# A four-layer graph network on one core: the turn back of layer 3 is moved between the groups, packed lists go through bf16 products, layer 0 gets a new order, and the last group is scaled on VectorE

### What does this kernel compute?

```python
x = _layernorm(x + _L0_gnn_ref(adj, x, attn))              # attention on x itself
x = _layernorm(x + _L1_gnn_ref(x, adj))                   # max over the neighbours
x = _layernorm(x + _L2_gnn_ref(x, adj))                   # max over the neighbours
x = _layernorm(x + _L3_gnn_ref(x, adj, W, a))             # attention on h = x @ W

# attention (layer 0: emb = x; layer 3: emb = h):
e = leaky_relu(s_src[:, None] + s_dst[None, :], 0.2)
e = where(adj > 0, e, very_low)
out = softmax(e, axis=1) @ emb
```

### What was edited?

- Layer 3: `bring_home(g)` now stands right behind the sums of its own group g, and waits for that group's normalised rows; VectorE builds the matrices of group 0 before group 0's scores and those of group g+1 at the end of its work for group g. The last group is no longer scattered; it goes through `bring_home` in two pieces, and its last half is copied out by VectorE.
- Layer 3, last group: the gathered rows are multiplied by their weights on VectorE and no more on ScalarE.
- The packed lists of neighbours, and in layers 0 and 3 the packed scores, go through TensorE in bf16: the indices as two halves, the scores as three parts (`split3`) that are added afterwards. `unpack_dst` so waits for VectorE's split, which waits for the gathers.
- Layer 0: `decode` is cut into two halves of four tiles, the sorting product starts tile by tile as its 0/1 matrices come, and the tables of steps have a new order.

```diff
--- before.py
+++ after.py
@@ -110,21 +110,21 @@
 STEPS = {0: 15, 1: 7, 2: 7, 3: 16}
 
 
-DVE_AFTER = {7: ["decode0", "classes0"], 8: ["rank0"], 9: ["index0", "lone_a0"], 10: ["turn0"], 11: ["lone_b0"], 12: ["pack0"], 14: ["lone_d0"],
-             15: ["decode1", "classes1"], 16: ["rank1"], 17: ["index1", "lone_a1"], 18: ["lone_b1", "score0"], 19: ["weigh0"], 20: ["pack1"],
-             21: ["split0"], 22: ["splitb0", "lone_d1"],
-             23: ["decode2", "classes2"], 24: ["rank2"], 25: ["index2", "lone_a2", "norm0"], 26: ["lone_b2", "turn1", "score1"],
-             27: ["weigh1"], 28: ["pack2", "split1"], 29: ["splitb1"], 30: ["lone_d2"],
-             31: ["decode3", "classes3", "rank3", "index3", "lone_a3", "norm1", "turn2", "lone_b3", "score2", "weigh2", "pack3", "turn3",
-                  "lone_d3", "split2", "splitb2", "score3", "weigh3", "norm2", "split3", "splitb3",
+DVE_AFTER = {3: ["decode_a0"], 7: ["decode_b0", "classes0"], 8: ["rank0"], 9: ["index0", "lone_a0"], 10: ["pack0", "lone_b0"],
+             11: ["decode_a1"], 12: ["turn0"], 15: ["decode_b1", "classes1", "lone_d0"], 16: ["rank1"], 17: ["index1", "lone_a1"],
+             18: ["pack1", "lone_b1"], 21: ["lone_d1", "score0", "weigh0", "decode_a2"], 22: ["split0"],
+             23: ["decode_b2", "classes2", "splitb0"], 24: ["rank2"], 25: ["index2", "lone_a2"], 26: ["pack2", "lone_b2"],
+             27: ["norm0", "turn1", "decode_a3"], 28: ["lone_d2", "score1", "weigh1"], 29: ["split1"], 30: ["splitb1"],
+             31: ["decode_b3", "classes3", "rank3", "index3", "lone_a3", "lone_b3", "pack3", "norm1", "turn2", "lone_d3", "score2", "weigh2",
+                  "turn3", "split2", "splitb2", "score3", "weigh3", "norm2", "split3", "splitb3",
                   "late_score3", "late_weigh3", "late_split3", "late_splitb3", "norm3"]}
-PE_AFTER = {9: ["places0"], 10: ["permute0"], 11: ["lone_a0"], 12: ["packs0"], 13: ["lone_c0"],
-            17: ["places1"], 18: ["permute1"], 19: ["lone_a1", "score0"], 20: ["packs1"], 21: ["weigh0"], 22: ["lone_c1"],
-            24: ["back0"], 25: ["places2"], 26: ["permute2"], 27: ["lone_a2", "score1"], 28: ["packs2", "weigh1"], 29: ["lone_c2"],
-            31: ["back1", "places3", "permute3", "lone_a3", "packs3", "score2", "weigh2", "lone_c3", "back2", "score3", "weigh3", "back3",
+PE_AFTER = {9: ["places0"], 10: ["permute0", "packs0", "lone_a0"], 13: ["lone_c0"],
+            17: ["places1"], 18: ["permute1", "packs1", "lone_a1"], 20: ["lone_c1"], 22: ["score0", "weigh0"],
+            25: ["places2"], 26: ["permute2", "packs2", "lone_a2", "back0"], 27: ["lone_c2"], 29: ["score1", "weigh1"],
+            31: ["back1", "places3", "permute3", "packs3", "lone_a3", "lone_c3", "score2", "weigh2", "back2", "score3", "weigh3", "back3",
                  "late_weigh3", "late_back3"]}
-ACT_AFTER = {14: ["lone_b0"], 21: ["lone_b1", "score0"], 23: ["split0"], 28: ["norm0"], 29: ["lone_b2", "score1"],
-             31: ["split1", "norm1", "lone_b3", "score2", "split2", "score3", "norm2", "split3", "late_score3", "late_split3", "norm3"]}
+ACT_AFTER = {13: ["lone_b0"], 20: ["lone_b1"], 24: ["score0", "split0"], 27: ["lone_b2"], 28: ["norm0"],
+             31: ["score1", "split1", "lone_b3", "norm1", "score2", "split2", "score3", "norm2", "split3", "late_score3", "late_split3", "norm3"]}
 
 
...
@@ -485,12 +491,15 @@
                     sp.dma_start(rows_in(table3, s0 + CUT, GT - CUT), h[:, s0 + CUT:s0 + GT, :]).then_inc(table_written[3], 16)
                     sp.wait_ge(h_copied, g * HALVES + 2)
                     sp.dma_start(rows_in(table3, s0, CUT), h[:, s0:s0 + CUT, :]).then_inc(table_written[3], 16)
-                for g in range(G - 1):
+                for g in range(G):
                     for j in range(HALVES):
                         t0 = g * GT + j * HT
-                        sp.wait_ge(home_copied, g * HALVES + j + 1)
+                        if g == G - 1 and j:
+                            sp.wait_ge(last_home_copied, 1)
+                        else:
+                            sp.wait_ge(home_copied, g * HALVES + j + 1)
                         sp.dma_start(out_rows[:, t0:t0 + HT, :], ranked[:, t0:t0 + HT, 0:F]).then_inc(out_written, 16)
-                sp.wait_ge(out_written, 16 * (G - 1) * HALVES)
+                sp.wait_ge(out_written, 16 * G * HALVES)
             with sp.Else():
                 for layer in range(4):
                     d = DENSE[layer]
@@ -630,19 +639,6 @@
                     pool.wait_ge(table_written[layer], 16 * G * HALVES)
                     for g in range(G):
                         gather(layer, g, table, width)
-
-                def scatter(c):
-                    s = (G - 1) * GT + c
-                    pool.indirect_dma_start(out=out, out_offset=bass.IndirectOffsetOnAxis(ap=out_index[:, c:c + 1], axis=0),
-                                            in_=record[:, s, 0:F], in_offset=None).then_inc(out_scattered, 16)
-
-                pool.wait_ge(normed_act, act_norms(3, G - 1))
-                for c in range(CUT, GT):
-                    scatter(c)
-                pool.wait_ge(normed_dve, dve_norms(3, G - 1))
-                for c in range(CUT):
-                    scatter(c)
-                pool.wait_ge(out_scattered, 16 * GT)
...
@@ -769,14 +763,13 @@
 
                 for g in range(G):
                     exponential(G + 1 + g)
-                    scale_rows(G + 1 + g)
+                    if g < G - 1:
+                        scale_rows(G + 1 + g)
                     normalise(3, g, 0, CUT, GT)
                     if g == G - 1:
                         exponential(2 * G + 1)
-                        scale_rows(2 * G + 1)
                     root(3, g, 1, 0, CUT)
-                    if g:
-                        bring_home(g - 1)
+                    bring_home(g)
...
             def permute(g):
-                pe.wait_ge(sel_made, g + 1)
-                for c in range(GT):
-                    for t in range(GT):
-                        last = mm(ps_perm[:, c, :], sel[:, t, c * P:(c + 1) * P], data[:, g * GT + t, :], start=(t == 0), stop=(t == GT - 1))
+                for t in range(GT):
+                    pe.wait_ge(sel_made, g * GT + t + 1)
+                    for c in range(GT):
+                        last = mm(ps_perm[:, c, :], sel[:, t, c * P:(c + 1) * P], data[:, g * GT + t, :],
+                                  start=(t == 0 and c == 0), stop=(t == GT - 1 and c == GT - 1))
                 last.then_inc(permuted, 1)
...
             def pack_lists(g):
+                if g == 0:
+                    pe.wait_ge(shifts_copied, 1)
                 pe.wait_ge(perm_read, g + 1)
-                into_packs(ps_pack, lambda k: index_f[:, spill_chunk(k), k:k + 1]).then_inc(pack_placed, 1)
-
-            def unpack_dst(layer, g, width):
-                pe.wait_ge(gathered_a[g], 16 * a_slots * (layer + 1))
+                for b in range(NPACK):
+                    inside = [i for i in range(NSPILL) if SPILL[i][2] == b]
+                    for i in inside:
+                        k, size, _, start = SPILL[i]
+                        d = P - size - start
+                        last = mm(ps_pack[:, 2 * b:2 * b + 2], shifts_bf[:, P + d:2 * P + d], lists_bf[:, spill_chunk(k), :, k],
+                                  start=(i == inside[0]), stop=(i == inside[-1]))
+                last.then_inc(pack_placed, 1)
+
+            def unpack_dst(layer, g):
+
+                pe.wait_ge(dst_split, (layer // 3) * G + g + 1)
                 misc_free()
-                got = gat(layer, g, width)
-                for i, (_, _, b, _) in enumerate(SPILL):
-                    last = mm(ps_dst(layer)[:, i:i + 1], to_row[:, i, :], got[:, PACK_SLOT + b, C_SDST:C_SDST + 1], start=True, stop=True)
+                for i, (_, size, b, start) in enumerate(SPILL):
+                    d = P - size - start
+                    last = mm(ps_dst(layer)[:, 3 * i:3 * i + 3], shifts_bf[:, P - d:2 * P - d], dst_parts[:, b, :], start=True, stop=True)
                 last.then_inc(dst_unpacked, 1)
...
-                def bring_home(g):
+                def bring_home(g, lo, hi):
+
                     pe.wait_ge(turn3_made, g + 1)
+                    if hi == GT:
+                        pe.wait_ge(normed_act, act_norms(3, g))
+                    if lo == 0:
+                        pe.wait_ge(normed_dve, dve_norms(3, g))
                     for j in range(HALVES):
-                        if g:
+                        if g and hi == GT:
                             pe.wait_ge(home_copied, (g - 1) * HALVES + j + 1)
-                        for i in range(HT):
-                            for c in range(GT):
+                        for c in range(hi - 1, lo - 1, -1):
+                            for i in range(HT):
```

(113 more changed lines are left out.)

5 lines of the change are left out of this document (2 added, 3 removed).

### What did one profiled run look like?

One profiled execution on the slowest core, in us unless ns is written; L12 is line 12 of the kernel. 1 busy time (PEld: TensorE's weight loads), 2 busy tenths in 40 slices (PEclk: granted clock), 3 DMA queues, 4 the chain that ended last, 5 costly groups with the idle time before them and its releaser, 6 DMA issues.

```text
span 1010.9 us, 10745 instructions
## 1 busy us (share of the span) xinstructions
PE 530.7 (53%) x3908; PEld 462.6 (46%) x3908; DVE 468.8 (46%) x1510; ACT 258.1 (26%) x410; POOL 580.6 (57%) x662
## 2 busy tenths in 40 slices
PE   2548699789488766124527003141216044686693
PEld 0215368678487756124527003131115044686693
DVE  5347763974851533466483506062442014343621
ACT  4757553642100320000000001010102023414151
POOL 4104777275373007777777377777761777777602
PEclk9868869969669777657667555555556557596877
DMA  9999996842121002232332112222221222232301
GB/s 363 413 429 417 406 406 237 323 117 42 41 49 31 22 22 48 52 75 54 73 74 54 46 52 52 75 67 60 73 47 32 53 55 54 54 74 53 71 4 42
DMA packets 36985, 119.05 MB, mean 118 GB/s; under 512 B 10680, under 2 KB 22720, under 8 KB 32576
## 3 DMA queue, kind: packets, MB, share of 16 engines
q1 hardware_dynamic: 17664, 79.29, 19.8%
q0 software_dynamic: 18688, 38.83, 17.4%
q10 hardware_dynamic: 576, 0.20, 0.1%
HBM read 107.67 MB, written 10.60 MB: 117 GB/s over the span
## 4 chain that ended last, share of the span: by engine, by line
POOL 32%; PE 30%; DVE 16%; issue 13%; DMA 7%; ACT 2%; SPq 0%; DVEq 0%; ACTq 0%; POOLq 0%
POOL big L603 20%; POOL work L603 12%; PE bank L898 7%; DMA work<-in_adj_dram 5%; PE bank L1026 4%; PE bank L931 4%; PE bank L864 4%; PE bank L961 3%; PE bank L829 3%; DVE sel_mem L1278 2%; PE bank L908 2%; PE bank L876 2%; DVE work L1456 1%; DVE sel_mem L1198 1%; DVE moments L1392 1%
## 5 line engine op out<-in xcount | busy, mean ns | idle before, releaser
L603 POOL DMA_INDIRECT big<-table,index x348 | 340.7, 979 | 295.1 <-issue 104.2
L603 POOL DMA_INDIRECT work<-table,index x212 | 200.5, 946 | 64.6 <-issue 64.6
L693 ACT ACTIVATE work<-work 128x4096 bf16<-128x4096 uint32 x32 | 115.7, 3614 | 72.6 <-PE bank L829 38.4
L678 ACT ACTIVATE deviation<-variance 128x5 f32<-128x5 f32 (+2 forms) x32 | 6.6, 206 | 419.4 <-DVE variance L1397 419.4
L993 PE MATMUL bank<-ranked,sel_mem 128*128 128x128 f32 x512 | 66.2, 298 | 87.2 <-DVE sel_mem L1446 87.2
L993 PEld LDWEIGHTS bank<-ranked,sel_mem 128*128 128x128 f32 x512 | 65.5, 214 | 88.2 <-DVE sel_mem L1446 88.2
L829 PE MATMUL bank<-work,fold_w 128*128 128x512 bf16 x256 | 77.1, 456 | 0.0
L982 PE MATMUL bank<-big,to_row 128*128 128x128 f32 x88 | 17.2, 381 | 87.6 <-DMA big<-table,index 73.7
L898 PE MATMUL bank<-big,shifts 128*128 128x128 f32 (+1 forms) x324 | 61.0, 363 | 0.0
L1456 DVE TENSOR_REDUCE big<-big 128x128 f32<-128x896 f32 (+5 forms) x24 | 31.2, 1299 | 62.1 <-DMA big<-table,index 61.6
L864 PE MATMUL bank<-score,shifts 128*128 128x1 f32 x176 | 35.8, 336 | 43.6 <-DVE score L1326 43.6
(11 more groups left out here) (221 smaller groups left out, 949.2 us busy)
## 6 DMA issues: line engine op xcount, KB each, us to landing
work<-in_adj_dram SPq DMA_DIRECT2D x32, 2048.0 KB, 12.2
big<-table,index POOLq DMA_INDIRECT x348, 2.6
work<-table,index POOLq DMA_INDIRECT x212, 2.5
table<-record SPq DMA_DIRECT2D x1, 2112.0 KB, 16.4
table<-ranked SPq DMA_DIRECT2D x8, 258.0 KB, 4.6
sel_mem<-in_x_dram SPq DMA_DIRECT2D x1, 2048.0 KB, 9.2
out_dram<-ranked SPq DMA_DIRECT2D x6, 256.0 KB, 2.4
table<-work SPq DMA_DIRECT2D x4, 325.0 KB, 2.4
```

The source lines that it names most:

```text
L603: pool.indirect_dma_start(out=got[:, slot, :], out_offset=None, in_=table, in_offset=bass.IndirectOffsetOnAxis(ap=ap, axis=0)).then_inc(la ...
L693: nc.scalar.activation(mask_buf[t % 2], adj_buf[t % 3].bitcast(U32), ACT.Copy, accum_out=row_sum[:, t:t + 1]).then_inc(masked, 1)
```

### How long did it take before?

| | before |
|---|---|
| median of 3 runs | 1011.49 us (1009.36 to 1013.87) |
| the profiled execution: own time, span | 1012.58 us, 1010.9 us |
| busy share PE / DVE / ACT / POOL | 53% / 46% / 26% / 57% |
| layer 0 ends with the store into the table of layer 1, begun at | 376.3 us |
| layer 3: the first gather of its groups is issued at | 778.5 us |
| 376 to 778 us (layers 1 and 2): POOL, PE, DVE busy | 273.1, 128.7, 182.8 us of 402 |
| 824 to 960 us: POOL, PE, DVE, ACT busy | 100.6, 90.8, 60.0, 48.1 us of 136 |
| 960 to 1011 us: POOL, PE, DVE, ACT busy | 7.8, 31.1, 10.2, 17.9 us of 51 |
| granted TensorE clock, 187-246 / 824-960 / 960-1011 us | 0.86 / 0.73 / 0.77 |

### Did it help?

New time over old: 1.033, so slower.

The changed kernel is slower: 1046.92 us median of 4 runs (1045.88 to 1047.06) against 1012.68 us (1009.36 to 1015.19) of the kernel before beside it, a ratio of 1.033 with a 95% interval of 1.0296 to 1.0364. The span of the profiled execution went from 1010.9 to 1045.2 us.

What follows compares the result with a forecast made beforehand. The prediction took the gathers to pace layer 3, and after the change the serial steps of each group. It summed 1011.5 + 32 (layer 3 cycles) + 3 (end) - 22 (layer 0) to about 1024 us, range 1006 to 1040.

Steps and rivals of the forecast that it cites:

- 56 us for the cycle: Layer 3: one group's steps stand in a row, with 2 us for the split, so a cycle takes 56 us instead of 45.
- 32 us for the three cycles: Layer 3: the longer cycle over three groups costs 33 us less the small slack, about 32 us.
- The term for the turn back: Layer 3: the turn back of a group, in a row with the group's other steps, takes 14.5 us of each cycle.
- 2 us for the split of the packed scores: Layer 3: the split now follows the gathers and can no longer hide, estimated at 2 us.
- The failed step: Layer 0: cheaper bf16 unpacking products, the halved decode and the lone rows' product taken off the path gain 22 us.
- strongest rival: Layer 0: saved products on the path in nearly every group, earlier last tile and gathers: 45 us, 1001 us; faster had chance 0.14.
- The tail: End of layer 3: some 5 us saved, but the last group's own turn back costs more than the scatter, about 3 us lost net.

### Why was the prediction wrong?

**The main cause of the outcome.** The kernel became 34 us slower because in layer 3 the turn back of a group was put right behind the group's own sums, where TensorE has to wait for the group's normalised rows, while its 0/1 matrices stayed in one buffer. VectorE has to wait for the turn back before it may build the next matrices, and the next group's scores stand behind these in its program. This chain was there before, but the turn back in it was that of the group before, whose rows were long normalised, and with 45.5 us it was level with the gathers (45.0 us for a group). With the new order 7.9 us of normalising came into it, the turn back took 2.6 us more and the scores 1.5 us more, and a cycle took 57.8 us. The three are 38.6 us longer together. The wait of VectorE for the turn back grew from 13.1 to 52.0 us. The new order alone, in the kernel before, took 1031.0 us against 1009.8 us; with the turn back of layer 3 and the scatter put back, the otherwise changed kernel takes 1014.3 us against 1046.9 us; and when the wait was cut by half buffers, with the same work everywhere, 18 us came back (1028.9 us). A second buffer for the matrices was not tried.

**Right: the direction, and in the main the mechanism.** The prediction said that layer 3 would lose its overlap because the next matrices overwrite what the turn back reads, and gave 56 us for the cycle; it took 57.8 us. Its 32 us for the three cycles were short by 6.6 us. It took the gathers for the pace of the kernel before; they set only the first of the three cycles, and the other two were already the chain through the buffer. As both take 45 us, that this left the sum unharmed is luck.

**The term for the turn back.** It was taken as 14.5 us from a place where TensorE came straight from other work. After the change TensorE is idle for 7.9 us before it, the granted clock is 0.50 at its start, and it takes 17.1 us. That is 2.6 us in each cycle. The estimate of 2 us for the split of the packed scores was too high: from the first step of group 0's scores to the product for the weights it took 3.5 us before and 4.6 us after, 1.1 us more, and in group 1 3.3 and 4.6 us.

**The failed step: 22 us gained in layer 0.** The sum took 22 us off for layer 0, and its strongest rival 45 us. The layer ended at 375.4 us instead of 376.3, a gain of 0.9 us, which is no more than two traces of one and the same layer 0 differ by. The prediction counted saved products of TensorE as if nothing would wait in their place. They were saved: the product that unpacks the scores took 0.4 to 0.5 us instead of 4.8, and TensorE's busy time up to 376 us fell from 271 to 255 us. But the search, up to the last folded tile, took 9 us longer (255.4 against 246.0 us), and what follows the last tile 10 us less (120 against 130 us). In the search TensorE now waits 11.5 us for scores, 6.9 us for masks, 3.9 us for the split. Each engine runs its steps in order, and the new tables put the weights right behind the scores and the exponential behind the mask of a tile whose transfer had not landed. Moving that one exponential one tile ahead let the layer end 5.0 us earlier. With the tables of before the changed kernel folds its last tile at 243.2 us, 12 us earlier, and then takes 7 us longer to the end of the layer; put back in the kernel that also had layer 3's old turn back, they were worth 4.8 us (1009.5 against 1014.3 us). With both put back TensorE's busy time up to 376 us is 246 us, 25 us less than before, and yet what remains, bf16 packing and the last group's products on VectorE among it, has a ratio of 0.9982 (0.9954 to 1.001) to the kernel before: no gain that can be measured. With the old tables too TensorE waits at the unpacking of the scores, now for VectorE's split, 19.5 us in the search where the kernel before waited 9.2 us; that these waits eat the time of the saved products is what the trace suggests, no run isolated it. How the few microseconds split between the bf16 packing, the halved decode and the sorting product by tiles was not tried.

**The tail: 3 us lost were forecast, 2.4 us were gained.** From group 3's product for the weights to the end it took 48.4 us before and 46.0 us after. The last group's turn back stands in it with 15.1 us, but before, group 2's stood there with 14.5 us. Up to the last issue of the scatter it took 39.4 us before, and up to the last copy 42.7 us after, so 3.4 us were lost there, as forecast. What the prediction had no term for is the time behind: 9.0 us behind the last issue of the scatter, 3.3 us behind the last copy of the plain transfers, 5.7 us gained.

**The range.** 1006 to 1040 us leaned on layer 0. With no gain there its own terms give 1012 + 32 + 3, or 1047 us. That this is the measured time is luck: layer 3 cost 6.6 us more, the tail 5.4 us less and the rest some 2 us less than those terms.

### What carries over to other kernels?

When work is moved to fill a gap, follow the buffer that it reads: if the next group's preparation overwrites it, and the preparation stands ahead of the next group's first step in the program of its engine, they form one serial chain, and whatever the move puts into it is paid in full in every group. A wait for each part of the buffer gave half of the loss back here; a second buffer is the other way, not tried. A chain that is level with the pace hides behind it, so add it up before the move. Products taken off an engine count only where the engine does not then stand waiting, so read the gain from what ends its waits, not from its busy time. And take the duration of a group of products from a place where TensorE comes from the same state, idle or busy.

### What did the runs show of the hardware?

A scatter by indirect transfers had a longer end than plain transfers. In the four kernels with the scatter the span ended 9.0 us after the last indirect issue was done on GpSimd (1001.9 to 1010.9, 1017.2 to 1026.2, 1002.7 to 1011.7 and 1000.8 to 1009.8 us); in the four with plain transfers it ended 3.0 to 4.5 us after the last copy (1041.9 to 1045.2, 1035.7 to 1040.2, 1025.7 to 1028.7 and 1035.9 to 1039.2 us). The same 64 products of 128x128 in fp32, 128 records, took 14.5 us at the full granted clock and 16.6 to 17.1 us when TensorE had stood idle for some 8 us before them.
